# Cross-attention on TensorE: the second chunk of maxima of a key tile issued before the first half of the values

### What is the reference?

```python
def _L0_xattn_ref(q, k, v, mask, W_q, b_q, W_k, b_k, W_v, b_v, W_o, b_o):
    ...
    qh = proj(q, W_q, b_q)
    kh = proj(k, W_k, b_k)
    vh = proj(v, W_v, b_v)
    scores = jnp.einsum('bhqd,bhkd->bhqk', qh, kh) / jnp.sqrt(jnp.float32(D_K))
    ...
    attn = jax.nn.softmax(scores, axis=-1)
    context = jnp.einsum('bhqk,bhkd->bhqd', attn, vh)
    context = context.transpose(0, 2, 1, 3).reshape(B, S, D_MODEL)
    return context @ W_o.T + b_o
```

### What was edited?

In each key tile the ring's slot b is issued before the first half of the values, right behind slot a, and no longer behind that half. The same instructions are issued; the order in which the ring's entries follow each other stays, and so does VectorE's program.

```diff
                     before = (it, j - 1) if j else (it - 1, STEPS - 1) if it else None
                     score_pair(it, j, 0)
                     ring(a)
+                    ring(b)
                     if before is not None:
                         values(*before, 0)
-                    ring(b)
                     score_pair(it, j, 1)
                     ring(c)
                     if before is not None:
```

### What did one profiled run look like?

How to read it: one execution, slowest core, us unless ns; L and a number is a source line. 1 busy time by engine, 2 the same in 40 slices (tenths; PEclk the granted TensorE clock), 3 DMA queues, 4 the chain that set the end, 5 groups by cost and what they waited for, 6 DMA issues and landing times.

```text
span 1358.2 us, 25692 instructions
## 1 busy us (share of the span) xinstructions
PE 1263.7 (93%) x9814; PEld 830.5 (61%) x9814; DVE 1028.6 (76%) x1677; ACT 860.9 (63%) x1653; POOL 291.3 (21%) x433
## 2 busy tenths in 40 slices
PE   7999988997799999999999999998899999999990
PEld 4588877884344444444444444444357999999990
DVE  3377756776789899999999999635744888888873
ACT  1366655652388888888888888763124766667750
POOL 1125333432100200000000000013233333333323
PEclk9999999997799999999999999999999999999996
DMA  6540002007225310000000000104003666666634
GB/s 211 167 58 1 1 1 56 1 2 99 98 29 71 50 14 2 1 2 1 2 2 2 2 2 2 48 16 144 1 25 144 214 214 210 200 199 199 211 87 132
DMA packets 36801, 99.20 MB, mean 73 GB/s; under 512 B 7144, under 2 KB 20388, under 8 KB 30308
## 3 DMA queue, kind: packets, MB, share of 16 engines
q1 hardware_dynamic: 30044, 86.59, 21.5%
q0 software_dynamic: 6144, 8.65, 3.6%
q10 hardware_dynamic: 520, 2.67, 1.6%
HBM read 79.52 MB, written 18.12 MB: 72 GB/s over the span
## 4 chain that ended last, share of the span: by engine, by line
PE 82%; DVE 7%; ACT 5%; DMA 2%; issue 2%; SPq 1%; POOL 1%; DVEq 0%; ACTq 0%; POOLq 0%
PE o_ps L1102 16%; PE gu_ps L89 13%; PE e_ps L1117 10%; PE a_ps L1042 10%; PE d_ps L89 7%; PE scores L89 6%; PE y L89 4%; PE pj L249 3%; PE gu_ps L1669 3%; DVE chunk_max L1194 2%; PE turned L558 2%; PE d_ps L1678 1%; ACT xprobs L1182 1%; ACT probs L650 1%; PE a_ps L1065 1%
## 5 line engine op out<-in xcount | busy, mean ns | idle before, releaser
L1194 DVE TENSOR_REDUCE chunk_max<-a_ps 128x2 f32<-128x800 f32 (+1 forms) x512 | 479.8, 987 | 57.5 <-PE a_ps L1042 50.7
L1182 ACT ACTIVATE xprobs<-e_ps 128x512 f32<-128x512 f32 (+1 forms) x832 | 451.4, 596 | 104.3 <-PE e_ps L1117 98.1
L1102 PE MATMUL o_ps<-xprobs,cv 128*32 128x256 f32 (+1 forms) x3328 | 267.8, 394 | 4.8 <-ACT xout_sb L1170 4.2
L1042 PE MATMUL a_ps<-k_stack,q_stack 50*128 50x400 f32 (+1 forms) x768 | 157.7, 396 | 0.0
L1117 PE MATMUL e_ps<-q_stack,k_stack 52*128 52x512 f32 (+1 forms) x624 | 145.2, 445 | 0.3 <-DMA q_stack<-max_rows 0.3
L1102 PEld LDWEIGHTS o_ps<-xprobs,cv 128*32 128x32 f32 (+1 forms) x3328 | 65.8, 108 | 122.5 <-issue 67.0
L1042 PEld LDWEIGHTS a_ps<-k_stack,q_stack 50*128 50x128 f32 x768 | 73.3, 183 | 80.0 <-issue 35.4
L89 PE MATMUL gu_ps<-xgT,w_parts_gate 128*128 128x256 f32 x768 | 113.2, 283 | 2.3 <-DVE e_product L1901 1.4
L89 PE MATMUL gu_ps<-xgT,w_parts_up 128*128 128x256 f32 x768 | 113.0, 283 | 0.0
L999 POOL CAST max_part<-neg_max 128x16 fp32r<-128x16 f32 x16 | 3.2, 198 | 491.8 <-DVE neg_max L1202 491.8
L1117 PEld LDWEIGHTS e_ps<-q_stack,k_stack 52*128 52x128 f32 (+1 forms) x624 | 69.4, 180 | 58.6 <-ACT xprobs L1182 43.2
(11 more groups left out here) (241 smaller groups left out, 1803.1 us busy)
## 6 DMA issues: line engine op xcount, KB each, us to landing
w_raw_gate<-in_wg SPq DMA_DIRECT2D x16, 1024.0 KB, 5.2
w_raw_up<-in_wu SPq DMA_DIRECT2D x16, 1024.0 KB, 4.8
w_raw_down<-in_wd SPq DMA_DIRECT2D x16, 1024.0 KB, 4.9
q_stack<-q_parts SPq DMA_DIRECT2D x18, 256.0 KB, 10.1
k_parts<-v SPq DMA_DIRECT2D x2, 1602.0 KB, 5.9
q_parts<-q_part SPq DMA_DIRECT2D x6, 512.0 KB, 3.6
k_stack<-k_parts SPq DMA_DIRECT2D x6, 400.5 KB
k_stack<-k_parts ACTq DMA_DIRECT2D x6, 400.5 KB
```

What stands on the lines that cost most here:

```text
L1042: mm = pe.matmul(a_ps[place["chunk", c] % 2][:, BLK * ab:BLK * ab + b - a], queries(s, n, p)[rows, qt * P:(qt + 1) * P], s.k_stack[p // 4] ...
L1102: mm = pe.matmul(o_ps[VW * h:VW * (h + 1), at], s.cv[0:rows, j, G * g + h, :], probs[0:rows, (it * STEPS + j) % 2, h, at], start=(j == 0 a ...
L1182: act.activation(probs[0:rows, (it * STEPS + j) % 2, h, :], e_ps[at % 3][0:rows, :], ACT.Exp).then_inc(exp_done, 1)
L1194: dve.tensor_reduce(chunk_max[:, it % 2, 2 * pair:2 * pair + 2, qt, quarter], a_ps[at % 2][:, :].rearrange("p (a n) -> p a n", a=2)[:, :, ...
```

### What were the times without the change?

| quantity | value |
|---|---|
| time, median of 3 runs | 1370.56 us (1362.09 to 1371.6) |
| profiled execution, its own time | 1360.57 us |
| profiled execution, span | 1358.2 us |
| TensorE busy over the span | 1263.7 us (93%) |
| VectorE busy over the span | 1028.6 us (76%) |
| ScalarE busy over the span | 860.9 us (63%) |
| chunk maxima on VectorE (L1194), 512 reductions | 479.8 us busy, 987 ns mean |
| exponentials on ScalarE (L1182), 832 instructions | 451.4 us busy, 596 ns mean |

### What was expected?

TensorE and VectorE were taken as both close to full. Four places at 0.25 us and four at 0.1 make 1.4 us per pass, 21 us over about 15 passes, cut to 15 us: 1386 us, range 1368 to 1402.

### Did it help?

Slower: a run takes 1.7% more time than it did.

| | before | changed |
|---|---|---|
| time, median of 4 runs of one series | 1366.32 us (1359.6 to 1371.6) | 1386.88 us (1383.45 to 1391.64) |
| span of the profiled execution | 1358.2 us | 1386.7 us |
| one full pass of the cross-attention, median of 14 | 33.68 us | 35.22 us |

The kernel is slower by 1.66%: the ratio is 1.0166, with a 95% interval of 1.0122 to 1.0209. The two medians lie 20.6 us apart, 1.5%. A pass is read as the time over its 13 key tiles in the timeline; it grew by 1.54 us. The 14 passes that are read so, the second to the fifteenth of 16, took 475.72 us before and 496.56 us afterwards, so 20.8 us lie there. The two profiled executions lie further apart, by 28.5 us: the other 7.7 us lie ahead of these passes (4.7 us, the first pass with its own chunks among it) and behind them.

The account below looks back on a forecast made before the run.

Parts of the forecast that it names:

- Direction and time: Whole kernel: slower, 1386 us in 1368 to 1402; chance of slower by over 1% 0.64, within 1% 0.29, faster 0.07.
- The place read from the timeline: Where two chunks stand back to back: the second waits about 0.25 us for the third of five reductions, values behind it.
- The waits in the kernel before: TensorE before the change: its 63 waits for a reduction are at most 0.4 us each, like the gap after values.
- The four tiles with slots a and b filled, at 0.25 us each: Four of a pass's 13 key tiles, two chunks back to back: each place loses about 0.25 us.
- The four tiles with a single moved chunk, at 0.1 us each: Four more key tiles of a pass, where a single second chunk moves up: each loses about 0.1 us.
- The 6 us taken off for waits at the turn of a pass: Turn of a pass: part of the 21 us loss falls into waits there, so 15 us was taken.
- VectorE can't win it back: Behind a pair of chunks: VectorE sees a longer stretch without a new chunk and can't recover the loss; no size given.
- The opposite outcome: Whole kernel not slower: later values find exponentials ready, the ring drains faster, waits vanish, 1367 us; within 1% had chance 0.29.

### Why was the prediction right, and where its terms were off?

- **Main cause of the outcome.** TensorE waits for reductions. The ring has two buffers, so a chunk can't begin before VectorE has reduced the chunk two places ahead. Moved ahead of the first half of the values, a chunk asks for its buffer before that reduction, of some 0.94 us, has ended; TensorE runs in program order, so the values and scores behind the chunk wait with it. Shown: with reductions cut from 989 to 573 ns by leaving out half of their keys, the changed order cost 0.19 us per pass; with full ones it cost 1.54 us, 20.8 us over the 14 passes that were read. The kernel went from 1366.32 to 1386.88 us, ratio 1.0166 (1.0122 to 1.0209).
- **Direction and time.** Slower was forecast, 1386 us in a range of 1368 to 1402, from a base of 1370.56 us. That the measured 1386.88 us is within 1 us of it is luck: the base in the same series was 1366.32 us, so the increase was 20.6 us, where 15 us had been forecast.
- **The place read from the timeline.** It was forecast that in the first tile of a pass the second chunk would start when the third of five reductions in a row ended, after a wait of about 0.25 us. This mechanism was right: in the changed kernel that reduction ends at 686.30 and the chunk loads its weights at 686.33, after a gap of 0.48 us. The tile grew by 0.35 us, more than forecast.
- **The waits in the kernel before.** It was forecast that the ring hardly holds TensorE up there, as its waits don't exceed the gap that follows the values anyway. That is nearly so: with halved reductions a pass of the old order is 0.24 us shorter, 0.22 of it in tile 10 (a pass's key tiles are counted from 0).
- **The four tiles with slots a and b filled, at 0.25 us each.** They grew by 0.35, 0.16, 0.19 and 0.18 us, 0.88 in sum where 1.0 was forecast. Two things were missed. The places aren't independent: with these four moved alone, two of the tiles lost 0.58 and 0.59 us instead of 0.16 and 0.19; in the one that was read, the chunk two places ahead was then reduced later. And the last one is no pair of chunks, as slot a holds the transpose of the maxima there. Its 0.18 us is no wait for a reduction: it stays with short reductions (2.60 against 2.40 us). The chunk was pushed between the transpose and values, whose weights have one form (128x32). The Trainium skill (TensorEngine Tiling (Array Packing), Key Properties) has a rule that may bear on it: a change of the tiling mode drains TensorE. The trace agrees only in part: a gap of 0.19 us opens between the chunk's weight loads and those of the values, but the chunk follows the transpose, also of another form, as closely as the values did before (0.12 and 0.13 us). No run tests it, so the cause of these 0.18 us stays open.
- **The four tiles with a single moved chunk, at 0.1 us each.** This term was too small: 0, 0.25, 0.11 and 0.29 us, 0.65 in sum instead of 0.4. With these moved alone the kernel took 1376.35 us, ratio 1.011.
- **The 6 us taken off for waits at the turn of a pass.** This step failed. The tile at the turn lost 0.35 us, and the next one, in which TensorE waits for ScalarE's copy of the results, is as long as before (2.90 us). Nothing fell into that wait. Without the discount the forecast increase would have been 21 us, next to the measured 20.6; the two mis-sized terms above nearly cancel (0.88 for 1.0 and 0.65 for 0.4, together 1.53 for 1.4 us per pass).
- **"VectorE can't win it back."** It didn't: the five tiles without a moved chunk are as long as before, to 0.01 us, and VectorE's idle time ahead of reductions rose from 57.5 to 77.3 us on the page.
- **The opposite outcome**, that values which start later find their exponentials ready and the waits vanish, didn't come about as a whole. From 430 to 840 us the profile does name an exponential less often in front of the values' weight loads (55 times, 16.3 us, instead of 120 times, 34.0 us). But the loads' waits for reductions rose from 32.6 to 47.7 us in the same stretch, and the pass got longer.

### What carries over to other kernels?

In a ring with few buffers, space the entries in program order by the consumer's time for one entry. Here eight of a pass's 34 entries were moved forward by one half of the values (0.64 us in the timeline), nothing was added, and the kernel took 1.66% longer. Read the consumer's timeline for the end of the reduction that the moved entry needs, and count what stands behind the entry, because the producer's whole queue waits with it. Don't add up the places one by one: a move at one place shifts the buffer times of the next, and here a part of the change, the four tiles with slots a and b filled, cost 1.91 us per pass where all of it cost 1.54.

### What was not expected of the hardware?

- Halving a reduction's input from 800 to 400 elements took it from 987 to 574 ns, and in the old order the kernel gained only 0.4% (0.9961, 0.9927 to 0.9995), although VectorE had been busy for 37.20 of 40 us. A pass gained 0.24 us, of which 0.22 lie in tile 10 (2.83 to 2.61 us). A nearly full engine wasn't the limit, as long as TensorE seldom had to wait for a buffer.
- A gap of 0.41 us in front of TensorE's weight loads follows nearly every half of the values (295 of 316 from 430 to 840 us in the kernel before), whether the profile names a reduction, an exponential or nothing as its releaser, and with halved reductions too (292 of 317). So its name in the list of waits is no evidence of a wait. Evidence is a gap that no values precede and that goes when the reductions are cut: ahead of the second chunk of a pair it was 0.48 us in the first tile of a pass and 0.29 us in tile 3, and at most 0.05 us in both with halved reductions.
